# An edge convolution on one core: set-up reordered, table b with its own staging, 29 picked steps for 28

## The chip, the core and the metric

The program runs on one core of a Trainium2 chip. The metric is device time in microseconds (us), the median of several executions; lower is better. The engines are PE (matmul; PEld is its weight load), DVE (vector), ACT (scalar), POOL (GpSimd) and SP, which only issues transfers.

## What is computed

6250 nodes have 64 features; 200,000 edges are sorted by their target node `dst`. The features are normalised over the nodes (a batch norm), every edge gets a message from a small two-layer network, each node takes the maximum of its messages, and a layer norm closes it:

```python
mean, var = jnp.mean(x, axis=0), jnp.mean(jnp.square(x - mean), axis=0)
xn = (x - mean) * jax.lax.rsqrt(var + BN_EPS) * gamma + beta
xi, xj = xn[dst], xn[src]
feat = jnp.concatenate([xi, xj - xi], axis=-1)          # 128 wide
h = jax.nn.relu(feat @ W1 + b1)                         # HID = 128
msg = h @ W2 + b2
agg = jax.ops.segment_max(msg, dst, num_segments=N_NODES)
agg = jnp.where(jnp.isfinite(agg), agg, 0.0)
out = _layernorm(x + jax.nn.relu(agg), axis=-1)
```

## The kernel before

**Tables.** The batch norm is folded into W1. feat @ W1 is then a sum of one row of table a, for the edge's target, and one row of table b, for its source. Both tables have one row per node. Table a is written to `a_dram` as three bf16 parts of each fp32 value, table b to `b_dram` in fp32 (6250 rows of 512 bytes, 3.2 MB).

**The loop.** The edges lie in 98 windows of two steps each, so NI = 196 steps of 2 x 512 edges. In step k PE forms the hidden layer of step k (target rows by a one-hot product with `aw`, line 1207, and source rows), the messages of step k - 1 (line 1182), turns the running maxima of step k - 2 (line 1188) and picks the segments' last ones out (line 1226). DVE takes the running maximum along the edges (line 988). ACT evicts (lines 683, 688) and makes the one-hots of the windows (lines 640, 644).

**Three ways to get source rows.** The first NX = 12 gathered steps read x by index (POOL, line 494, 92 transfers). The others read table b by index: eight indirect transfers each (`gather_wide`, line 511), turned by PE in line 1197. PICKED = 28 steps gather nothing: their rows are selected by products with one-hots over all TN = 49 tiles of 128 nodes. DVE compares (line 916, one instruction per tile), PE multiplies (`wide`, line 1138, two products of 512 columns, and `narrow`, line 1145, two more), and the step takes the result in line 1214. A table `fill` spreads these PICKED x 49 tiles evenly over steps 2 to NI - 8, at most 9 in a step. `node_keys(m)` on ACT (line 633) needs segment m of `src`, broadcast by SP (`load_src(m)`, line 350); the second one, node_keys(1), is called in step 1.

**The set-up.** SP loads src's first block, x, dst and the rest of src. PE transposes x (line 1062), ACT copies it and sums (line 575). DVE reduces the sums (line 785), PE folds them, ACT squares (line 579), PE folds again, and DVE makes the scaled weights (lines 810 to 817). In between DVE makes the window keys and the steps of dst (lines 804 to 808). Table a is made in 13 banks of PSUM, two at a time, one from each half of the partitions of xt (`table_tiles`, line 1086). For each bank ACT copies the first bf16 part (line 596), DVE subtracts (line 823), ACT copies the second (line 602), DVE makes the third (line 829). SP stores every pair of banks from one of AS = 4 slots (line 377). Table b comes behind (line 1118), evicted by ACT (line 620) and DVE (line 855), and stored by SP (line 391). It is staged in xb's free units and in the slots of table a, so from the third group on it waits until table a's stores have left them. Then DVE makes bias1 (line 858) and the flag that says whether dst is in order (lines 860 to 876). On the flag all engines branch. SP then loads window 0's rows of table a, windows 1 to 3, and segment 1 of src.

Of the kernel before, what the change touches and what calls it, by code (L numbers as in the profile page):

```python
# [6 lines left out]
def edge_conv_program(nc, x, src, dst, gamma, beta, W1, b1, W2, b2, out):  # L7
# [13 lines left out]
    P = 128  # L21
# [29 lines left out]
    PICKED = 28  # L51
    REST = 8
    NX = 12
    NXB = 8
    NS = 4
# [54 lines left out]
    with ctx:  # L110
# [6 lines left out]
        def sem(name):  # L117
# [91 lines left out]
        b_st = [xb[:, NX // 2 + g, :, :, :] for g in range(2)] + \  # L209
            [a_slots[:, g, 0:TG * 2 * HID].rearrange("p (t h c) -> p t h c", t=TG, h=2) for g in (3, 0, 1, 2)] + [xb[:, NX // 2, :, :, :]]  # L210
# [48 lines left out]
        win_in, par_in = sem("win_in"), sem("par_in")  # L259
# [12 lines left out]
        b_ps, b_even, b_odd, b_first, b_out = sem("b_ps"), sem("b_even"), sem("b_odd"), sem("b_first"), sem("b_out")  # L272
# [48 lines left out]
        def _(sp):  # L321
# [63 lines left out]
            b_table = b_dram.rearrange("(p t) c -> p t c", t=TN)  # L385
            for g in range(AG):
                t0, t1 = 2 * g * TG, min(TN, 2 * g * TG + 2 * TG)
                sp.wait_ge(b_even, g + 1)
                sp.wait_ge(b_odd, min(g + 1, AU - AG))
                for p0, p1 in ((0, 112), (112, PN)):  # L390
                    sp.dma_start(b_table[p0:p1, t0:t1, :], b_st[g][p0:p1, :, :, :].rearrange("p t h c -> p (t h) c")[:, 0:t1 - t0, :])\
                        .then_inc(b_first if g == 0 else b_out, 16)
# [37 lines left out]
            with sp.If(windowed == 1):  # L430
# [4 lines left out]
                for w in range(1, NS):  # L435
                    load_window(w)
# [21 lines left out]
            with sp.Else():  # L458
                sp.wait_ge(xp_out, 16)
                sp.wait_ge(b_first, 32)  # L460
                sp.wait_ge(b_out, 32 * (AG - 1))
# [15 lines left out]
        def _(pool):  # L477
# [20 lines left out]
            def gather_wide(i):  # L498
                k = gathered[NX + i]
                u = wide_slot(i)  # L500
                if i == 0:
                    pool.wait_ge(b_first, 32)
                    pool.wait_ge(b_out, 32 * (AG - 1))
# [33 lines left out]
            with pool.Else():  # L537
                for u in range(NX):
                    pool.wait_ge(rows_in[u], landed(u))
# [12 lines left out]
        def _(act):  # L552
            act.wait_ge(pads_ready, 3)
# [4 lines left out]
            for h in range(2):  # L558
                act.dma_start(w_b[h * C:(h + 1) * C, :], W1[C:2 * C, :]).then_inc(par_in, 16)
                act.dma_start(gam[h * C:(h + 1) * C, :], gamma.rearrange("(c a) -> c a", a=1)).then_inc(par_in, 16)  # L560
                act.dma_start(bet[h * C:(h + 1) * C, :], beta.rearrange("(c a) -> c a", a=1)).then_inc(par_in, 16)
                act.dma_start(w_a[h * C:(h + 1) * C, :], W1[0:C, :]).then_inc(par_in, 16)
            act.dma_start(w2[:, :], W2).then_inc(par_in, 16)
            act.dma_start(b1c[:, :], b1.rearrange("(c a) -> c a", a=1)).then_inc(par_in, 16)
            act.dma_start(b2b[:, :], b2.rearrange("(a c) -> a c", a=1).to_broadcast([P, C])).then_inc(par_in, 16)
# [5 lines left out]
            act.activation(bn[:, 2:3], eps_col[:, :], ACT.Sqrt).then_inc(warm, 1)  # L571
# [13 lines left out]
            for g in range(4):  # L585
                x_hi_piece(g)
# [4 lines left out]
            def split_hi(u):  # L591
                n = unit_tiles(u)
                act.wait_ge(a_ps, u // 2 + 1)
# [19 lines left out]
            for g in range(AG):  # L613
                n = min(TG, TH - g * TG)
                act.wait_ge(b_ps, g + 1)
                if g >= 2:
                    act.wait_ge(a_out[(AG + g - 2) % AS], 32 * len(range((AG + g - 2) % AS, AG, AS)))
                if g == AG - 1:
                    act.wait_ge(b_first, 32)
# [32 lines left out]
            for g in range(4, XG):  # L652
                x_hi_piece(g)
# [95 lines left out]
        def _(dve):  # L749
# [33 lines left out]

            dve.wait_ge(xt_sb, AG)
# [15 lines left out]
            dve.wait_ge(par_in, 176)  # L800
            chain(dve.tensor_tensor(w_ab[:, :], w_a[:, :], w_b[:, :], ALU.subtract))

            dve.wait_ge(dst_in, 96)
            chain(dve.tensor_scalar(win_key[:, :], dst_r[:, :, 1:2].rearrange("w h a -> w (h a)"), -1.0, None, ALU.add))
            chain(dve.memset(win_key[0:1, 0:1], -1.0))
            for h in range(2):
                dve.tensor_scalar(keys[:, h, :], dst_r[:, h, 1:WE + 1], win_key[:, h:h + 1], None, ALU.subtract).then_inc(keys_ready, 1)
            dve.tensor_tensor(step[:, :, :], dst_r[:, :, 1:WE + 2], dst_r[:, :, 0:WE + 1], ALU.subtract).then_inc(step_ready, 1)
# [23 lines left out]
            def take_src(n):  # L832
                b0, b1 = SRC_GROUPS[n]
                dve.wait_ge(src_ps, n + 2)
                dve.tensor_copy(src_ix[:, b0:b1, :, :],
                                ps_src[(n + 1) % 2][:, 0:(b1 - b0) * 2 * SB].rearrange("p (b h q) -> p b q h", h=2, q=SB))\
                    .then_inc(src_ix_ready, 1)

            dve.wait_ge(step_ready, 1)
            dve.tensor_scalar(reset[:, :, :], step[:, :, 0:WE], SCALE, None, ALU.mult).then_inc(reset_ready, 1)  # L840
            split_rest(0)
            for u in range(AU):
                if u + 1 < AU:
                    split_rest(u + 1)
                if u == 0:
                    dve.wait_ge(src_in, 32)
                    dve.tensor_copy(src_f[:, :, 1:NB, :], src_tv[0:SB, :, 1:NB, :]).then_inc(src_f_ready, 1)
                split_lo(u)
                if u in (3, 5, 7):
                    take_src((u - 3) // 2)  # L850
            for g in range(AU - AG):
                dve.wait_ge(b_ps, g + 1)
                if g >= 2:
                    dve.wait_ge(a_out[(AG + g - 2) % AS], 32 * len(range((AG + g - 2) % AS, AG, AS)))
                dve.tensor_copy(b_st[g][0:PN, 0:TG, 1, :], ps_a[(2 * (AG + g) + 1) % 4][0:PN, :].rearrange("p (t c) -> p t c", c=HID))\
                    .then_inc(b_odd, 1)
            dve.wait_ge(bias_ps, 1)
            dve.tensor_tensor(bias1[:, :], ps_bias, b1c[:, :], ALU.add).then_inc(weights_ready, 1)
            dve.wait_ge(win_in, 32)
            chain(dve.memset(first_a[:, 0, 0:1], 0))  # L860
# [468 lines left out]
```

## Time and profile before

| | |
|---|---|
| median of 3 runs | 1714.1 us (1712.35 to 1714.42) |
| the profiled execution | 1719.49 us |
| its span | 1717.7 us |
| mean granted clock of PE | 0.979 |
| busy: PE, DVE, POOL, ACT | 93%, 75%, 75%, 51% of the span |
| moved by the DMA engines | 202.31 MB, mean 118 GB/s |

A row of the timeline begins with the start and the duration in us. Square brackets hold the idle time of the engine ahead of it and what ended it. A row of the chain gives start and duration of a piece of the path that ended last.

### The profile page before, as it was taken

The page shows a single profiled execution, that of the slowest core. Times are in us where ns is not written, and L with a number is a line of the kernel's source. Part 1 is how long each engine was busy: PE and PEld are TensorE (multiplying, and loading weights), DVE is VectorE, ACT ScalarE, POOL GpSimd, SP SyncE. Part 2 cuts the span into 40 slices and gives each one's busy share as a digit, 9 for nine tenths or more (in the row PEclk, how much of TensorE's full clock was granted, in tenths as well). Part 3 has the DMA queues.
Part 4 walks back from the last instruction along what each step waited for, and adds up shares of the span by engine and source line. Part 5 has one row for each costly group of instructions (what it writes and reads, how often), then busy time and mean ns, then how long its engine had stood idle before and what let it go on. Part 6 is the DMA issues. An engine that isn't in the chain of part 4 may idle for free.

```text
span 1717.7 us, 31624 instructions
## 1 busy us (share of the span) xinstructions
PE 1605.7 (93%) x12117; PEld 877.2 (51%) x12305; DVE 1291.8 (75%) x2061; ACT 871.6 (51%) x966; POOL 1285.6 (75%) x1356
## 2 busy tenths in 40 slices
PE   4579999999999999999999999999999999999984
PEld 3334555555555555555555555555555555555542
DVE  5558787787877877878778778788787787877843
ACT  4455554455455444555455445454455454555452
POOL 7777777777777777777777777777777777777774
PEclk9879999999999999999999999999999999999996
DMA  6744344444444444434444444454444544444331
GB/s 173 223 130 121 98 125 116 120 125 102 122 112 126 112 117 121 125 100 123 112 125 120 105 125 124 113 120 102 127 118 103 128 115 118 123 104 126 102 92 19
DMA packets 132832, 202.31 MB, mean 118 GB/s; under 512 B 74828, under 2 KB 76937, under 8 KB 132648
## 3 DMA queue, kind: packets, MB, share of 16 engines
q0 software_dynamic: 43440, 85.03, 24.0%
q1 hardware_dynamic: 87946, 115.04, 21.1%
q8 instruction: 97, 1.59, 0.4%
q10 hardware_dynamic: 1294, 0.20, 0.1%
q14 instruction: 55, 0.45, 0.1%
HBM read 189.19 MB, written 12.60 MB: 117 GB/s over the span
## 4 chain that ended last, share of the span: by engine, by line
PE 89%; ACT 3%; DVE 2%; issue 2%; SPq 1%; DMA 1%; ACTq 1%; POOLq 0%; POOL 0%; DVEq 0%
PE ps_g L1138 34%; PE ps_g L1145 17%; PE ps_mr L1182 11%; PE ps_h L1197 8%; PE ps_mr L1188 5%; PE ps_acc L1226 5%; PE ps_h L1207 5%; PE ps_h L1214 3%; DMA a_dram<-oh 1%; DMA src_t<-in_src 1%; PE ps_h L1216 1%; ACT hid L688 0%; DVE runmax L988 0%; ACT best L644 0%; ACT best L640 0%
## 5 line engine op out<-in xcount | busy, mean ns | idle before, releaser
L511 POOL DMA_INDIRECT xb<-b_dram,src_ix x1248 | 1181.8, 947 | 380.4 <-issue 378.9
L916 DVE TENSOR_SCALAR oh<-ps_k 128x1024 bf16<-128x1024 bf16 x1372 | 849.3, 678 | 1.0
L1138 PE MATMUL ps_g<-oh,xtab 128*128 128x512 bf16 x2556 | 587.2, 379 | 27.5 <-issue 26.2
L1138 PEld LDWEIGHTS ps_g<-oh,xtab 128*128 128x128 bf16 x2744 | 253.3, 98 | 347.9 <-issue 66.5
L683 ACT ACTIVATE best<-ps_mr 128x512 f32<-128x512 f32 x196 | 116.9, 596 | 538.8 <-PE ps_mr L1188 528.2
L1145 PE MATMUL ps_g<-oh,xtab 128*64 128x512 bf16 x2744 | 329.5, 379 | 0.8 <-DVE oh L916 0.8
L969 DVE TENSOR_TENSOR best<-ps_acc,last_key 128x336 f32<-128x336 f32 x196 | 99.0, 505 | 270.3 <-PE ps_mr L1188 267.0
L988 DVE TENSOR_TENSOR_SCAN runmax<-rb,runmax,ps_mr 128x512 f32<-128x512 bf16 x196 | 249.8, 1274 | 66.9 <-PE ps_mr L1182 65.1
L688 ACT ACTIVATE hid<-ps_h,bias 128x1024 f32<-128x1024 f32 x196 | 218.2, 1113 | 160.9 <-PE ps_h L1207 107.1
L1182 PE MATMUL ps_mr<-hid,w 128*64 128x512 f32 x784 | 215.5, 628 | 18.9 <-ACT best L683 17.7
L644 ACT ACTIVATE best<-best,ones 126x1024 bf16<-126x1024 bf16 x196 | 225.2, 1149 | 6.4
L640 ACT ACTIVATE best<-kb,minus_key 126x1024 bf16<-126x1024 bf16 x196 | 222.9, 1137 | 0.0
L1145 PEld LDWEIGHTS ps_g<-oh,xtab 128*64 128x64 bf16 x2744 | 148.5, 109 | 112.2 <-issue 11.9
L1226 PEld LDWEIGHTS ps_acc<-best 128*42 128x42 f32 x3136 | 117.4, 119 | 118.1 <-issue 107.1
L1197 PE MATMUL ps_h<-ident,xb 128*128 128x128 f32 x1248 | 164.2, 275 | 0.0
L1197 PEld LDWEIGHTS ps_h<-ident,xb 128*128 128x128 f32 x1248 | 142.9, 142 | 0.4 <-issue 0.3
L1226 PE MATMUL ps_acc<-best 128*42 128x65 f32 x3136 | 124.6, 221 | 1.4 <-ACT best L683 1.4
L1188 PE MATMUL ps_mr<-ident,runmax 128*128 128x128 f32 x784 | 120.5, 277 | 5.7 <-DVE runmax L988 5.7
L1188 PEld LDWEIGHTS ps_mr<-ident,runmax 128*128 128x128 f32 x784 | 96.1, 142 | 51.2 <-issue 13.1
L1207 PE MATMUL ps_h<-best,aw 126*128 126x512 bf16 x392 | 119.3, 385 | 1.0 <-ACT best L644 1.0
L494 POOL DMA_INDIRECT xb<-in_x,src_ix x92 | 91.0, 989 | 30.3 <-issue 27.7
L1182 PEld LDWEIGHTS ps_mr<-hid,w 128*64 128x64 f32 x784 | 39.2, 136 | 115.7 <-issue 84.7
(181 smaller groups left out, 538.4 us busy)
## 6 DMA issues: line engine op xcount, KB each, us to landing
kb<-keys_dram SPq DMA_DIRECT2D x98, 504.0 KB
rb<-reset_dram SPq DMA_DIRECT2D x98, 256.0 KB
xb<-b_dram,src_ix POOLq DMA_INDIRECT x1248
src_t<-in_src SPq DMA_DIRECT2D x56, 256.0 KB
aw<-a_dram SPq DMA_DIRECT2D x196, 31.5 KB
a_dram<-oh SPq DMA_DIRECT2D x6, 672.0 KB, 3.8
xwin<-xp_dram SPq DMA_DIRECT2D x196, 10.5 KB
out<-y SPq DMA_DIRECT2D x182, 10.5 KB
```

Of the source, the lines that this page charges most:

```text
L511: pool.indirect_dma_start(xb[:, u, t, h, :], None, b_dram[:, :], bass.IndirectOffsetOnAxis(ap=src_ix[:, b, q + t, h:h + 1], axis=0))\
L640: act.activation(onehot[:, k % 2, :, :], kb[0:SR, s, :].rearrange("p (h e) -> p h e", h=2)[:, :, i * GE:(i + 1) * GE], ACT.Abs, bias=minus ...
L644: act.activation(onehot[:, k % 2, :, :], onehot[:, k % 2, :, :], ACT.Relu, bias=ones[0:SR, 0:1], scale=-1.0).then_inc(onehot_ready, 1)
L688: act.activation(hid[:, k % 2, :, :], ps_h[:, :, :], ACT.Relu, bias=bias1[:, :]).then_inc(hid_sb, 1)
L916: dve.tensor_scalar(oh[0:PN, n % NOH, :], node_keys_ps, n % TN + 0.5, None, ALU.is_equal).then_inc(oh_ready, 1)
L988: dve.tensor_tensor_scan(runmax[:, (k - 1) % 2, :], rb[:, s, i * GE:(i + 1) * GE], ps_mr[:, :], runmax[:, k % 2, GE - 1:GE], ALU.add, ALU. ...
L1138: last = pe.matmul(ps_g[:, h, :], xtab[0:PN, t, 0:2, :].rearrange("p w c -> p (w c)"), oh[0:PN, n % NOH, h * GE:(h + 1) * GE], start=t == ...
L1145: pe.matmul(ps_g[h * C:(h + 1) * C, h, :], xtab[0:PN, n % TN, 2, :], oh[0:PN, n % NOH, h * GE:(h + 1) * GE], start=False, stop=False)
L1182: last = pe.matmul(ps_mr[h * C:(h + 1) * C, :], w2[:, :], hid[:, j % 2, h, :], start=True, stop=True)
L1188: last = pe.transpose(ps_mr[:, t * P:(t + 1) * P], runmax[:, j % 2, t * P:(t + 1) * P], ident[:, :])
L1197: last = pe.matmul(ps_h[:, h, t * P:(t + 1) * P], xb[:, u, t, h, :], ident[:, :], is_transpose=True, start=t == 0, stop=False)
L1226: last = pe.matmul(ps_acc[h * 64:h * 64 + SL, p * C1:(p + 1) * C1], pick[:, j % 2, t * 2 + h, :], rows[:, j % 2, t * 2 + h, :], start=(i = ...
```

## The change

1. PICKED is 29. `fill`, `picked` and `gathered` follow: 1421 tiles for 1372, 155 steps that gather from table b for 156.
2. ACT issues four parameter transfers first (both halves of the partitions in one), then the load of its table, then the two reads of `first_a`. w2, b1 and b2 are issued behind the squares, with a semaphore of their own.
3. DVE makes keys, steps and most of the flag ahead of the reduction of x's sums, and the resets and src's indices ahead of the variance.
4. PE makes table a bank by bank (`table_unit`), each behind the release of the bank four before it; ps_order comes early.
5. Table b is staged in xb's units 6, 7, 4 and 5, in one slot of table a (the last, for group 4) and in kb's slots 3 and 2.
6. SP stores table b inside the branch, behind window 0's table and window 1, and waits for it before windows 2 and 3.
7. POOL gathers 8 steps of x ahead of the branch, and the other 4 behind it, when table b has landed, since its staging lies in their buffers.

```diff
-    PICKED = 28
+    PICKED = 29
+    NFIRST = 8
...
-        b_st = [xb[:, NX // 2 + g, :, :, :] for g in range(2)] + \
-            [a_slots[:, g, 0:TG * 2 * HID].rearrange("p (t h c) -> p t h c", t=TG, h=2) for g in (3, 0, 1, 2)] + [xb[:, NX // 2, :, :, :]]
+        b_st = [xb[:, u, :, :, :] for u in (NX // 2, NX // 2 + 1, NX // 2 - 2, NX // 2 - 1)] + \
+            [a_slots[:, AS - 1, 0:TG * 2 * HID].rearrange("p (t h c) -> p t h c", t=TG, h=2)] + \
+            [kb[:, u, :].bitcast(f32).rearrange("p (t h c) -> p t h c", t=TG, h=2) for u in (NS - 1, NS - 2)]
...
                 load_table(0)
-                for w in range(1, NS):
+                load_window(1)
+                b_table = b_dram.rearrange("(p t) c -> p t c", t=TN)
+                for g in range(AG):
+                    t0, t1 = 2 * g * TG, min(TN, 2 * g * TG + 2 * TG)
+                    sp.wait_ge(b_even, g + 1)
+                    sp.wait_ge(b_odd, min(g + 1, AU - AG))
+                    for p0, p1 in ((0, 112), (112, PN)):
+                        sp.dma_start(b_table[p0:p1, t0:t1, :], b_st[g][p0:p1, :, :, :].rearrange("p t h c -> p (t h) c")[:, 0:t1 - t0, :])\
+                            .then_inc(b_out, 16)
+                sp.wait_ge(b_out, 32 * AG)
+                for w in range(2, NS):
                     load_window(w)
                 load_src(1)
...
             pool.wait_ge(src_ix_ready, 2)
-            for g in range(NX):
+            for g in range(NFIRST):
                 gather(g)
             pool.wait_ge(flag_ready, 1)
             windowed = pool.value_load(in_order[0:1, 0:1], min_val=0, max_val=1)
             with pool.If(windowed == 1):
                 pool.wait_ge(src_ix_ready, 5)
+                pool.wait_ge(b_out, 32 * AG)
+                for g in range(NFIRST, NX):
+                    gather(g)
...
+            act.dma_start(w_b[:, :], twice(W1, C * HID, HID)).then_inc(par_in, 16)
+            act.dma_start(w_a[:, :], twice(W1, 0, HID)).then_inc(par_in, 16)
+            act.dma_start(gam[:, :], twice(gamma, 0, 1)).then_inc(par_in, 16)
+            act.dma_start(bet[:, :], twice(beta, 0, 1)).then_inc(par_in, 16)
...
-            def table_tiles(g):
-                q0, q1 = g * TG, min(TH, g * TG + TG)
-                if g >= 2:
-                    pe.wait_ge(a_lo, 2 * g - 2)
+            def table_unit(u):
+                g, h = divmod(u, 2)
+                q0, q1 = g * TG, min(TH, g * TG + TG) - (1 if h and g == AG - 1 else 0)
+                if u >= 4:
+                    pe.wait_ge(a_lo, u - 3)
                 for q in range(q0, q1):
-                    for h in range(min(2, TN - 2 * q)):
-                        last = pe.matmul(ps_a[(2 * g + h) % 4][0:PN, (q - q0) * HID:(q - q0 + 1) * HID],
-                                         xt[h * C:(h + 1) * C, q * PN:(q + 1) * PN], w_ab[h * C:(h + 1) * C, :], start=True, stop=True)
+                    last = pe.matmul(ps_a[u % 4][0:PN, (q - q0) * HID:(q - q0 + 1) * HID],
+                                     xt[h * C:(h + 1) * C, q * PN:(q + 1) * PN], w_ab[h * C:(h + 1) * C, :], start=True, stop=True)
                 last.then_inc(a_ps, 1)
```

The order of SP's queue around the branch. Before, the last stores of table b stand ahead of the flag (line 394), then come window 0's rows of table a (`aw`) and the keys of window 1 (`kb`):

```order
L391 DMA b_dram<-oh 16x1024
L391 DMA b_dram<-xb 112x128
L391 DMA b_dram<-xb 16x128
L394 TENSOR_LOAD in_order
L394 ISA x2
L430 COMPARE_AND_BRANCH
L397 TENSOR_LOAD first_a
L406 ISA
L406 DMA aw<-a_dram 126x128
```

In the changed kernel the branch comes right behind the last store of table a, and the 14 stores of table b lie between the resets (`rb`) of window 1 and the keys of window 2:

```order
L379 DMA a_dram<-oh 16x384
L388 TENSOR_LOAD in_order
...
L400 DMA aw<-a_dram 126x128
L367 DMA kb<-keys_dram 126x2048
...
L372 DMA rb<-reset_dram 128x1x1024
L436 DMA b_dram<-xb 112x1024
...
L436 DMA b_dram<-kb 112x128
L436 DMA b_dram<-kb 16x128
L367 DMA kb<-keys_dram 126x2048
```

So the stores of table b moved behind two loads and a branch, and two windows and src's segment stand behind them.

The order on DVE around the reduction of x's sums (`best<-best 128x1`), before:

```order
L782 TENSOR_TENSOR best<-ident 128x64 x2
L785 TENSOR_REDUCE best<-best 128x1
L787 TENSOR_SCALAR best<-ps_g 128x1
...
L801 TENSOR_TENSOR w_ab<-w_a,w_b 128x128
L804 TENSOR_SCALAR win_key<-dst_r 98x2
L805 MEMSET win_key 1x1
L807 TENSOR_SCALAR hid<-dst_r,win_key 98x1024 x2
L808 TENSOR_TENSOR step_t<-dst_r 98x2050
L810 TENSOR_SCALAR bn<-ps_g 128x1
```

And in the changed kernel:

```order
L783 TENSOR_TENSOR best<-ident 128x64 x2
L786 TENSOR_SCALAR win_key<-dst_r 98x2
L787 MEMSET win_key 1x1
L789 TENSOR_SCALAR hid<-dst_r,win_key 98x1024 x2
L790 TENSOR_TENSOR step_t<-dst_r 98x2050
L792 MEMSET first_a 1x1
L793 CAST first_f<-first_a 1x198
...
L804 TENSOR_SCALAR order<-first_f 1x1
L806 TENSOR_REDUCE best<-best 128x1
```

Keys, steps and 12 small instructions of the flag moved ahead of the reduction, with the waits for dst and for first_a.

## Rows read from the trace of the kernel before

**Rows 1.** The page's table of busy time: us, share of the span, instructions

```profile
PE 1605.7 (93%) x12117; PEld 877.2 (51%) x12305; DVE 1291.8 (75%) x2061; ACT 871.6 (51%) x966; POOL 1285.6 (75%) x1356
```

**Rows 2.** The page's chain that ended last, by line

```profile
PE ps_g L1138 34%; PE ps_g L1145 17%; PE ps_mr L1182 11%; PE ps_h L1197 8%; PE ps_mr L1188 5%; PE ps_acc L1226 5%; PE ps_h L1207 5%; PE ps_h L1214 3%; DMA a_dram<-oh 1%; DMA src_t<-in_src 1%; PE ps_h L1216 1%; ACT hid L688 0%; DVE runmax L988 0%; ACT best L644 0%; ACT best L640 0%
```

**Rows 3.** Windows: length, busy PE, PEld, DVE, ACT, POOL, PEclk, DMA, GB/s

```profile
400.00:600.00 200.00, 196.40 (x1519) 106.90 (x1542) 159.56 (x248) 104.64 (x110) 151.22 (x161) 1.00 0.46 117
```

**Rows 4.** Timeline of POOL: the 61st, the 93rd and the last gather

```profile
83.99 0.94 POOL L494 DMA_INDIRECT xb<-in_x,src_ix  x1 [0.30 <-issue]
...
124.13 0.94 POOL L511 DMA_INDIRECT xb<-b_dram,src_ix  x1 [0.30 <-issue]
...
1685.13 0.94 POOL L511 DMA_INDIRECT xb<-b_dram,src_ix  x1 [0.30 <-issue]
```

**Rows 5.** Timeline of PE: first transposes of x, first and last of gathered rows

```profile
7.70 1.11 PE L1062 MATMUL ps_x<-ident,late 128*128 128x128 f32 x4 [3.35 <-DMA late<-in_x]
...
201.78 1.04 PE L1197 MATMUL ps_h<-ident,xb 128*128 128x128 f32 x8
...
1694.32 1.79 PE L1197 MATMUL ps_h<-ident,xb 128*128 128x128 f32 x8
```

**Rows 6.** Timeline of PE: message products that bound steps of 9, 8, 9 tiles

```profile
1007.23 1.08 PE L1182 MATMUL ps_mr<-hid,w 128*64 128x512 f32 x4
...
1016.37 1.08 PE L1182 MATMUL ps_mr<-hid,w 128*64 128x512 f32 x4
...
1024.86 1.08 PE L1182 MATMUL ps_mr<-hid,w 128*64 128x512 f32 x4
...
1053.29 1.08 PE L1182 MATMUL ps_mr<-hid,w 128*64 128x512 f32 x4 [0.21 <-ACT best L683]
...
1063.55 1.08 PE L1182 MATMUL ps_mr<-hid,w 128*64 128x512 f32 x4
```

**Rows 7.** The chain up to 200 us: start, us, what

```profile
92.69 11.15 DMA src_t<-in_src
...
109.37 3.66 PE ps_g L1138 x13
```

**Rows 8.** Timeline of DVE in the set-up

```profile
18.85 0.16 DVE L785 TENSOR_REDUCE best<-best 128x1 f32<-128x7 f32 x1 [12.59 <-ACT best L575]
...
21.53 0.23 DVE L804 TENSOR_SCALAR win_key<-dst_r 98x2 f32<-98x2 int32 x1
...
25.45 0.15 DVE L810 TENSOR_SCALAR bn<-ps_g 128x1 f32<-128x1 f32 x1
...
29.50 0.70 DVE L823 TENSOR_TENSOR ps_x<-ps_x,oh 128x512 f32<-128x512 f32 x1 [1.30 <-ACT oh L596]
30.11 0.69 DVE L823 TENSOR_TENSOR ps_mr<-ps_mr,oh 128x512 f32<-128x512 f32 x1
...
54.15 0.28 DVE L829 TENSOR_TENSOR oh<-ps_x,oh 128x128 bf16<-128x128 f32 x1
...
68.58 0.06 DVE L860 MEMSET first_a<- 1x1 int32 x1
...
71.21 0.14 DVE L872 TENSOR_SCALAR order<-first_f 1x1 f32<-1x1 f32 x1
```

**Rows 9.** Groups of PE's instructions, 26 to 29.1 us: busy us, mean ns

```profile
L1086 PE MATMUL ps_mr<-w_ab,best 64*128 64x128 f32 x8 | 2.1, 438 | 0.0
```

**Rows 10.** Timeline of SP's queue: start, us of issue

```profile
59.39 2.78 SPq L391 DMA_DIRECT2D b_dram<-xb  x4
...
71.29 1.90 SPq L391 DMA_DIRECT2D b_dram<-xb  x2
...
76.76 0.32 SPq L365 DMA_DIRECT2D kb<-keys_dram  x1
...
79.55 0.48 SPq L365 DMA_DIRECT2D kb<-keys_dram  x1
```

**Rows 11.** Waits of all engines from 100 us on: us in total, times, longest

```profile
ACT best L633 <- DMA src_t<-in_src: 10.6, 1, 10.6
```

More of the change, by code:

```diff
@@ L537, in _ @@
             with pool.Else():
-                for u in range(NX):
+                for u in range(NFIRST):
                     pool.wait_ge(rows_in[u], landed(u))
@@ L651, in _ @@
             node_keys(0)
-            for g in range(4, XG):
+            for g in range(1, XG):
                 x_hi_piece(g)
@@ L782, in _ @@
                 dve.tensor_tensor(fold[:, h * C:(h + 1) * C], ident[:, 0:C], ident[:, C:P], ALU.add).then_inc(fold_sum_ready, 1)
+            dve.wait_ge(dst_in, 96)
+            chain(dve.tensor_scalar(win_key[:, :], dst_r[:, :, 1:2].rearrange("w h a -> w (h a)"), -1.0, None, ALU.add))
+            chain(dve.memset(win_key[0:1, 0:1], -1.0))
+            for h in range(2):
+                dve.tensor_scalar(keys[:, h, :], dst_r[:, h, 1:WE + 1], win_key[:, h:h + 1], None, ALU.subtract).then_inc(keys_ready, 1)
+            dve.tensor_tensor(step[:, :, :], dst_r[:, :, 1:WE + 2], dst_r[:, :, 0:WE + 1], ALU.subtract).then_inc(step_ready, 1)
+            dve.wait_ge(win_in, 32)
+            chain(dve.memset(first_a[:, 0, 0:1], 0))
+            chain(dve.tensor_copy(first_f[:, :, :], first_a[:, :, :]))
+            dve.sem_inc(firsts_ready, 1)
+            chain(dve.tensor_copy(first_o[:, :, :], first_a[:, :, :]))
+            chain(dve.tensor_copy(first_o[:, 1, 0:1], first_a[:, 0, NW:NW + 1]))
+            chain(dve.tensor_tensor(span[:, :, :], first_f[:, :, 1:NW + 1], first_f[:, :, 0:NW], ALU.subtract))
+            chain(dve.tensor_reduce(order[:, 0:1], span[:, :, :].rearrange("a h w -> a (h w)"), AX.X, ALU.max))
+            chain(dve.tensor_scalar(order[:, 1:2], order[:, 0:1], -1.0, float(SL - 1), ALU.mult, ALU.add))
+            chain(dve.tensor_scalar(order[:, 0:1], dst_r[0:1, 1, GE:GE + 1], -1.0, -1.0, ALU.mult, ALU.add))
+            chain(dve.tensor_tensor(order[:, 2:3], order[:, 0:1], first_f[:, 0, NW:NW + 1], ALU.add))
+            chain(dve.tensor_scalar(order[:, 0:1], first_f[:, 0, LB - 1:LB], -1.0, -float(SL), ALU.mult, ALU.add))
+            chain(dve.tensor_tensor(order[:, 3:4], order[:, 0:1], first_f[:, 0, NW:NW + 1], ALU.add))
+            chain(dve.tensor_scalar(order[:, 4:5], first_f[:, 1, LB - 1:LB], -1.0, float(N - SL), ALU.mult, ALU.add))
             dve.wait_ge(xt_sb, AG)
@@ L799, in _, with take_src @@
             dve.tensor_scalar(minus_key[0:SR, :], slot_key[0:SR, :], -1.0, None, ALU.mult).then_inc(cols_ready, 1)
-            dve.wait_ge(par_in, 176)
+            dve.wait_ge(par_in, 64)
             chain(dve.tensor_tensor(w_ab[:, :], w_a[:, :], w_b[:, :], ALU.subtract))
[L803 to L808, printed above, removed]
+            dve.wait_ge(step_ready, 1)
+            dve.tensor_scalar(reset[:, :, :], step[:, :, 0:WE], SCALE, None, ALU.mult).then_inc(reset_ready, 1)
+            def take_src(n):
+                b0, b1 = SRC_GROUPS[n]
+                dve.wait_ge(src_ps, n + 2)
+                dve.tensor_copy(src_ix[:, b0:b1, :, :],
+                                ps_src[(n + 1) % 2][:, 0:(b1 - b0) * 2 * SB].rearrange("p (b h q) -> p b q h", h=2, q=SB))\
+                    .then_inc(src_ix_ready, 1)
+            dve.wait_ge(src_in, 32)
+            dve.tensor_copy(src_f[:, :, 1:NB, :], src_tv[0:SB, :, 1:NB, :]).then_inc(src_f_ready, 1)
             dve.wait_ge(var_ps, 1)
@@ L876, in _ @@
             dve.tensor_scalar(in_order[:, :], order[:, 6:7], 0.0, None, ALU.is_ge).then_inc(flag_ready, 1)
+            for g in range(AU - AG):
+                dve.wait_ge(b_ps, g + 1)
+                if g == 4:
+                    dve.wait_ge(a_out[AS - 1], 32)
+                dve.tensor_copy(b_st[g][0:PN, 0:TG, 1, :], ps_a[(2 * (AG + g) + 1) % 4][0:PN, :].rearrange("p (t c) -> p t c", c=HID))\
+                    .then_inc(b_odd, 1)
+            dve.wait_ge(late_in, 48)
+            dve.wait_ge(bias_ps, 1)
+            dve.tensor_tensor(bias1[:, :], ps_bias, b1c[:, :], ALU.add).then_inc(weights_ready, 1)
             chain(dve.memset(ps_acc[:, 0:GE - SL], 0.0))
```

116 lines of the change are left out of this document (32 added, 84 removed).

## The prediction

> **What bounds the kernel now.** I read the table of busy time first, then the chain of waits, then single stretches. PE is busy for 1605.7 of 1717.7 us; POOL's 1285.6 us come with a gap of 0.30 us ahead of each gather, so it issues almost without a break too [rows 1, 4]. The two must be told apart, since the change adds work to PE and takes some from POOL. The chain that ended last runs 89% over PE, and its two longest pieces are the selection products of lines 1138 and 1145 [rows 2]. In the middle of the run PE is busy 196.40 of 200 us at a granted clock of 1.00, the 2.4 GHz level [rows 3]. What decides is the distance between a gather and its use: the first gather of b_dram starts at 124.13 us, the last at 1685.13 [rows 4]; PE turns the first such rows at 201.78 and the last at 1694.32 [rows 5]. A lead of 77.7 us has shrunk to 9.2 us at the end of the 156 steps and is not used up. So PE bounds the loop, and POOL has at the end 9.2 us left, less the time in which the last gather lands.
>
> **Term 1: one more picked step.** PICKED 29 for 28 adds TN = 49 tiles of selection: 49 comparisons on DVE, 98 wide and 98 narrow products on PE. Their price on PE is in the step periods. From one message product (line 1182) to the next, a step with 9 tiles takes 16.37 − 7.23 = 9.14 us, one with 8 takes 8.49 (1016.37 to 1024.86) [rows 6]. One tile is 0.65 us, 49 are 31.9 us. The step itself changes kind: with 9 tiles a picked one took 1053.29 to 1063.55, 10.26 us, against 9.14 for a gathered one [rows 6], which is 1.1 us more. Together +33.0 us, all of it on the path, because PE has no wait in the loop that they could fill. DVE gets 49 comparisons more; it is busy 75% [rows 1] and has room. POOL loses eight gathers at 0.94 and 0.30 us, 10 us, off the path [rows 4].
>
> **Term 2: when the selection can start.** PE is saturated only from 109.37 us, the first selection [rows 7]. What releases it is late: ACT's second node_keys waits for the second broadcast of src, whose transfer ends at 103.8 (92.69 + 11.15) [rows 7]. Everything that the set-up gains counts only so far as this transfer lands earlier. I follow it.
>
> Keys and flag move ahead of the reduction of line 785 on DVE. They are 4.0 us (line 804 at 21.53 to line 810 at 25.45) plus 12 small instructions from 68.58 to 71.35, 2.8 us [rows 8]. DVE must now wait for dst and for first_a, and behind DVE's wait stand the mean, the squares and the whole table. The trace of before has no such wait: dst was there by 21.53, and it lies behind x in SP's queue, whose first use on PE is at 7.70 [rows 5]. Between those ends I take 16, near the later one, since dst has x's 1.6 MB ahead of it. Then the reduction comes at 22.8 instead of 18.85 [rows 8], 4 us late; about one us comes back, as line 810 no longer stands behind the keys. Earliest dst: no delay. Latest: 9 us. ACT starts its copies earlier (six issues instead of thirteen ahead of them), but the wait on DVE takes that back. The three late issues lie behind the squares.
>
> Table a, bank by bank: between its first and last DVE instruction lie 24.9 us now, for 26 of about 0.6 us (29.50 to 30.11) and three copies of src's indices of the same size, 17.4 us of work [rows 8]. If DVE becomes the limit, the last one ends at 32 + 17.4, about 49.5, against 54.4. PE must deliver a bank in 1.2 us for that. The trace shows the first two banks, eight products, in 2.1 us when the halves alternate [rows 9]; a bank alone is between half of that and all of it. I take the near end, 1.1 us, because the nearest row, four fp32 products of 128 columns that don't alternate, has 1.11 us (line 1062) [rows 5]. The Trainium skill (TensorEngine Tiling (Array Packing), section Key Properties) says that different tiles of the array run loads and products in parallel, and the alternating halves 0 to 63 and 64 to 127 are such tiles. By that rule a bank alone takes as long as the pair, the table ends at about 56, and the sum is 6 us higher.
>
> Table b has staging of its own, so its wait for stores of table a falls away: from the table's end to bias1, just ahead of 68.58, lie 14 us before [rows 8]; I take 11.5, so bias1 comes at 61. SP then does some 13 us earlier what it did before from just ahead of 76.76 on [rows 10]: window 0's rows and window 1. But the 14 stores of b, issued from 59.39 to 73.19 [rows 10], now come behind these: from about 66 to 78, and SP waits until they land, about 80. From the keys of window 1 (76.76) to src's landing (103.8) are 27.1 us; window 1's own 2.8 us (to 79.55) go off [rows 7, 10], 24.3 are left. That gives src at 104. I take 101, a little earlier, because the stores of b are then out of the way of windows 2 and 3. The gain is 3 us. Ends: the loop could start 10 us earlier (ACT's and DVE's work between bias1 and the loop stays) and the stall of 10.6 us [rows 11] vanish, 21 us at most; or the later ends of dst and of the banks add up, 6 us lost.
>
> **Edits that cost nothing.** POOL now stops after 60 gathers, which end at 84 (32 are left from 83.99 to 124.13 [rows 4]); b has landed by then, and if not, POOL has its 9.2 us of lead, PE's 33 and its own 10 before it would matter. kb as staging delays only windows 2 and 3, which SP loads later anyway. The copies of x to bf16 (11 pieces after node_keys for 9 before, 0.3 us each) are ACT's, before the loop.
>
> **Sum.** The profiled execution took 1719.5 (span 1717.7 and 1.8 around it). 1719.5 + 33.0 − 3 = 1749.5. It ran 5.4 us over the median of the runs shown, 1714.1; I carry that off and forecast **1744 us**, 1.7% slower.
>
> **The rivals.**
> 1. *Faster: the gathers are the bound* and PE's business is slack. Then eight gathers less at 1.25 us give 1714 − 10 = 1704 us. For it: POOL's unbroken issue and only 9 us of lead at the end. Against: the lead is above zero to the last use and PE is full at a clock of 1.00. It decides from the point where the lead reaches zero. Chance 0.10, as I may misread a stream of modelled ends.
> 2. *The stall goes fully:* src's broadcast is in place when ACT wants it. 1714 + 33 − 21 = 1726 us. For it: 3.2 MB of b may drain while the windows are issued. Against: SP waits for them in between. Chance 0.14.
> 3. *The set-up gets longer:* a bank alone takes 2.1 us like the pair [rows 9], or dst lands near 21. For it: the halves that alternate may run together. Against: line 1062's 1.11 us. 1714 + 33 + 6 = 1753 us. Chance 0.15.
> 4. *Gains and losses cancel* to within 0.2%: the first selection would have to come at 76 (109.4 − 33). Chance 0.03.
>
> **How the numbers follow.** The forecast has 0.58. Its own range is 1738 to 1750: src landing 4 us either side of 101, and 0.01 us per tile. The range of 8 in 10 takes in rivals 2 and 3: 1725 to 1753. A measurement can tell about 0.2%, 3.4 us, from no change. Faster by more than that: 0.10; within it: 0.03; slower by more: 0.87.
>
> **What would show it.** Step periods unchanged per tile (9.14, 8.49 us) and 1421 comparisons for 1372; the lead of the last gather about 40 us; first selection at 103 to 110; the stall of ACT on src longer than before, since the loop starts earlier; table a over in some 18 us. I am wrong if PE waits on gathers anywhere, if a tile costs less than 0.4 us, or if the first selection comes before 85 us.

## The result and the profile after

The changed kernel takes 1760.7 us (median of 8 runs, 1759.0 to 1762.9) against 1714.4 for the kernel before on the same chip (8 runs, 1712.4 to 1719.5). The ratio is 1.0266 (95% interval 1.0253 to 1.0278): slower by 2.7%, outside the range of the prediction. The profiled execution took 1762.9 us, with a span of 1761.1 and a mean granted clock of 0.982; the span before was 1717.7, at 0.979. So the medians are 46.3 us apart and the profiles 43.4.

The page's table of busy time (us, share of the span, instructions), to be set beside [rows 1], and its chain by line, beside [rows 2]:

```profile
PE 1640.3 (93%) x12309; PEld 895.8 (51%) x12497; DVE 1317.9 (75%) x2111; ACT 873.3 (50%) x968; POOL 1278.7 (73%) x1348
...
PE ps_g L1139 33%; PE ps_g L1146 17%; PE ps_mr L1183 10%; PE ps_h L1198 7%; PE ps_mr L1189 5%; PE ps_acc L1227 5%; PE ps_h L1208 4%; PE ps_h L1215 3%; DVE oh L917 2%; DVE runmax L989 1%; ACTq L561 1%; DMA a_dram<-oh 1%; DMA src_t<-in_src 1%; SPq L436 1%; PE ps_h L1217 1%
```

PE does 34.6 us more, POOL 6.9 less, and the chain still runs over PE's two lines of selection. New in it are `ACTq L561` and `SPq L436`, an issue of ACT and one of SP: both lie in the set-up. The windows view, beside [rows 3] (length, busy PE, PEld, DVE, ACT, POOL, granted clock, DMA share, GB/s), shows the loop as full as before:

```profile
400.00:600.00 200.00, 196.67 (x1488) 106.17 (x1510) 155.87 (x244) 98.76 (x104) 151.56 (x160) 1.00 0.46 114
```

The step periods, from the timeline of PE, answer to [rows 6]: 8.49 us for a gathered step with 8 tiles, 10.26 for a picked and 9.14 for a gathered one with 9.

```profile
1005.08 1.08 PE L1183 MATMUL ps_mr<-hid,w 128*64 128x512 f32 x4
1013.57 1.08 PE L1183 MATMUL ps_mr<-hid,w 128*64 128x512 f32 x4
...
1051.14 1.08 PE L1183 MATMUL ps_mr<-hid,w 128*64 128x512 f32 x4 [0.21 <-ACT best L684]
1061.40 1.08 PE L1183 MATMUL ps_mr<-hid,w 128*64 128x512 f32 x4
1070.54 1.08 PE L1183 MATMUL ps_mr<-hid,w 128*64 128x512 f32 x4
```

The last gather (timeline of POOL) and the last turning of gathered rows (timeline of PE), beside [rows 4, 5], are now 50.2 us apart instead of 9.2, and PE waits for no gather in the whole trace:

```profile
1690.45 0.94 POOL L510 DMA_INDIRECT xb<-b_dram,src_ix  x1 [0.30 <-issue]
```

```profile
1740.64 1.09 PE L1198 MATMUL ps_h<-ident,xb 128*128 128x128 f32 x8
```

The surprise is ahead of the loop. The chain in order of time (start, us, what), beside [rows 7]:

```profile
4.26 12.70 ACTq L561
...
62.82 10.54 DMA a_dram<-oh
...
89.46 4.74 DMA b_dram<-kb
100.13 3.29 SPq L352
103.47 10.23 DMA src_t<-in_src
113.72 1.15 ACT best L634
...
119.24 3.33 PE ps_g L1139 x13
```

The first selection starts at 119.24 us, 9.9 later than before, where the prediction had it 3 earlier. The rest of the span splits at the first message product behind the last selection, 1659.91 us before and 1706.23 now. From the first selection to there the loop takes 1550.5 us before and 1587.0 now, 36.4 more. From there on all kernels of this document have the same 231 instructions on PE, and yet the time differs. The windows view has it, for the kernel before, for the changed one and for before29, an experiment further down:

```profile
1659.91:1717.70 57.79, 30.58 (x231) 18.52 (x230) 18.37 (x32) 20.30 (x25) 30.77 (x28) 0.71 0.15 30
```

```profile
1706.23:1761.10 54.87, 27.86 (x231) 17.41 (x230) 18.37 (x32) 20.30 (x25) 10.98 (x7) 0.79 0.06 5
```

```profile
1697.47:1749.50 52.03, 24.04 (x231) 14.71 (x230) 18.87 (x32) 20.41 (x25) 10.99 (x7) 0.84 0.06 5
```

In these three the stretch takes longer the lower its granted clock is. So the 43.4 us are 9.9 from the set-up, 36.4 from the loop and 2.9 back from an end at a higher clock. Without that luck of the one execution it would be 46.3, which is also the distance of the medians. The larger part of the miss is in the set-up, a smaller one in the loop. The timeline of ACT shows where the loss of the set-up begins:

```profile
0.77 1.18 ACTq L558 DMA_DIRECT2D w_b<-in_L_gnn_W  x1
1.97 0.55 ACTq L559 DMA_DIRECT2D w_a<-in_L_gnn_W  x1
2.55 1.68 ACTq L560 DMA_DIRECT2D gam<-in_L_gnn_gamma  x1
4.26 12.70 ACTq L561 DMA_DIRECT2D bet<-in_L_gnn_beta  x1
...
21.52 0.60 ACT L576 ACTIVATE best<-ps_x 128x512 f32<-128x512 f32 x1 [2.79 <-issue]
```

The issue of `bet`, one fp32 value for each of 128 partitions, keeps ACT's queue for 12.70 us, and the first copy of x comes at 21.52. DVE in the set-up, beside [rows 8]:

```profile
19.63 0.17 DVE L786 TENSOR_SCALAR win_key<-dst_r 98x2 f32<-98x2 int32 x1 [11.25 <-DMA dst_r<-in_dst]
...
26.55 0.14 DVE L804 TENSOR_SCALAR order<-first_f 1x1 f32<-1x1 f32 x1
27.22 0.16 DVE L806 TENSOR_REDUCE best<-best 128x1 f32<-128x7 f32 x1 [0.52 <-ACT best L576]
...
36.97 0.70 DVE L849 TENSOR_TENSOR ps_x<-ps_x,oh 128x512 f32<-128x512 f32 x1 [2.42 <-ACT oh L599]
...
58.81 0.28 DVE L855 TENSOR_TENSOR oh<-ps_x,oh 128x128 bf16<-128x128 f32 x1
...
67.17 0.15 DVE L877 TENSOR_TENSOR bias<-ps_g,b1c 128x1 f32<-128x1 f32 x1
...
94.22 0.69 DVE L901 COPY ps_k<-best 128x512 f32<-128x512 f32 x1 [18.81 <-DMA b_dram<-kb]
```

DVE waits 11.25 us for dst, then keys and flag take it to 26.7, and ACT's last sum comes just after. Both held the reduction of line 806, one behind the other. The queue of SP, beside [rows 10]:

```profile
74.19 0.92 SPq L400 DMA_DIRECT2D aw<-a_dram  x2
75.15 0.39 SPq L367 DMA_DIRECT2D kb<-keys_dram  x1
...
78.04 6.18 SPq L436 DMA_DIRECT2D b_dram<-xb  x8
84.74 1.52 SPq L436 DMA_DIRECT2D b_dram<-oh  x2
86.36 3.90 SPq L436 DMA_DIRECT2D b_dram<-kb  x4
94.22 0.32 SPq L367 DMA_DIRECT2D kb<-keys_dram  x1
```

Window 0's rows of table a can't be read before a_dram's stores have landed, at 73.36 (62.82 + 10.54). Before, SP issued the 14 stores of b over that time, from 59.39 to 73.19 [rows 10]; the chain of the kernel before has a_dram's landing at 67.19:

```profile
55.67 11.52 DMA a_dram<-oh
...
87.69 4.95 SPq L350
```

Now they come behind it, to 90.26, and SP then stands until they have landed, at 94.20. The second broadcast of src comes behind all of this. From the keys of window 1 to this broadcast SP took 10.9 us before (76.76 to 87.69) and takes 25.0 now (75.15 to 100.13). In the 25.0 are 16.2 for b's stores and their landing (78.04 to 94.22).

### The profile page after: what moved, and what is told of

Same layout as the page of the kernel before. It is cut to its first block, busy times and chain, and to the rows that moved or that the text cites. A ratio compares the mean times of both kernels' runs of the same rounds, so it can differ in the third digit from the quotient of the medians.

```text
span 1761.1 us, 32047 instructions
## 1 busy us (share of the span) xinstructions
PE 1640.3 (93%) x12309; PEld 895.8 (51%) x12497; DVE 1317.9 (75%) x2111; ACT 873.3 (50%) x968; POOL 1278.7 (73%) x1348
## 4 chain that ended last, share of the span: by engine, by line
PE 86%; DVE 4%; ACT 3%; issue 3%; SPq 2%; DMA 1%; ACTq 1%; POOLq 0%; POOL 0%; DVEq 0%
PE ps_g L1139 33%; PE ps_g L1146 17%; PE ps_mr L1183 10%; PE ps_h L1198 7%; PE ps_mr L1189 5%; PE ps_acc L1227 5%; PE ps_h L1208 4%; PE ps_h L1215 3%; DVE oh L917 2%; DVE runmax L989 1%; ACTq L561 1%; DMA a_dram<-oh 1%; DMA src_t<-in_src 1%; SPq L436 1%; PE ps_h L1217 1%
## 5 line engine op out<-in xcount | busy, mean ns | idle before, releaser
L917 DVE TENSOR_SCALAR oh<-ps_k 128x1024 bf16<-128x1024 bf16 x1421 | 878.1, 677 | 1.0
L1139 PE MATMUL ps_g<-oh,xtab 128*128 128x512 bf16 x2654 | 608.4, 379 | 27.3 <-issue 25.9
L1139 PEld LDWEIGHTS ps_g<-oh,xtab 128*128 128x128 bf16 x2842 | 262.8, 98 | 358.1 <-issue 65.1
L684 ACT ACTIVATE best<-ps_mr 128x512 f32<-128x512 f32 x196 | 116.9, 596 | 576.6 <-PE ps_mr L1189 573.1
L1146 PE MATMUL ps_g<-oh,xtab 128*64 128x512 bf16 x2842 | 340.1, 379 | 1.0 <-DVE oh L917 1.0
L1146 PEld LDWEIGHTS ps_g<-oh,xtab 128*64 128x64 bf16 x2842 | 154.4, 109 | 118.2 <-issue 12.3
```

What stands on the lines that cost most here:

```text
L917: dve.tensor_scalar(oh[0:PN, n % NOH, :], node_keys_ps, n % TN + 0.5, None, ALU.is_equal).then_inc(oh_ready, 1)
L1139: last = pe.matmul(ps_g[:, h, :], xtab[0:PN, t, 0:2, :].rearrange("p w c -> p (w c)"), oh[0:PN, n % NOH, h * GE:(h + 1) * GE], start=t == ...
L1146: pe.matmul(ps_g[h * C:(h + 1) * C, h, :], xtab[0:PN, n % TN, 2, :], oh[0:PN, n % NOH, h * GE:(h + 1) * GE], start=False, stop=False)
```

## The experiments

Each kernel ran on the same chip beside the kernel before. "First selection" is the start of the first wide product of the loop in the timeline of PE, "loop" the time from there to the first message product behind the last selection, and "end" the rest of the span. The last column is the distance from the last gather's issue to the last turning of gathered rows.

| kernel | median us | ratio, 95% | span | first selection | loop | end | last lead |
|---|---|---|---|---|---|---|---|
| before | 1714.4 | | 1717.7 | 109.4 | 1550.5 | 57.8 | 9.2 |
| after | 1760.7 | 1.0266, 1.0253 to 1.0278 | 1761.1 | 119.2 | 1587.0 | 54.9 | 50.2 |
| after28 | 1727.4 | 1.0046, 1.0033 to 1.0060 | 1726.0 | 117.4 | 1550.8 | 57.7 | 6.7 |
| before29 | 1756.8 | 1.0228, 1.0207 to 1.0249 | 1749.5 | 108.9 | 1588.6 | 52.0 | 47.4 |
| before27 | 1723.4 | 1.0036, 1.0024 to 1.0047 | 1721.6 | 109.6 | 1556.5 | 55.5 | 3.7 |
| after_par | 1760.4 | 1.0239, 1.0216 to 1.0263 | 1759.1 | 114.8 | 1588.9 | 55.3 | 50.2 |
| after_src | 1745.1 | 1.0177, 1.0159 to 1.0195 | 1741.8 | 102.7 | 1586.9 | 52.2 | 30.1 |
| after_pairs | 1762.6 | 1.0268, 1.0253 to 1.0283 | 1761.2 | 116.9 | 1589.0 | 55.3 | 50.2 |
| after_keys | 1758.0 | 1.0238, 1.0220 to 1.0255 | 1755.7 | 110.7 | 1587.3 | 57.7 | 46.7 |
| before_src | 1714.4 | 0.9987, 0.9978 to 0.9997 | 1714.6 | 98.0 | 1559.5 | 57.1 | 3.4 |
| best28 | 1717.0 | 1.0005, 0.9993 to 1.0018 | 1716.3 | 96.0 | 1563.1 | 57.2 | 3.3 |
| best29 | 1741.8 | 1.0140, 1.0116 to 1.0163 | 1740.6 | 97.1 | 1587.2 | 56.3 | 38.6 |

The medians of the kernel before were 1717.8 us beside after28, before29, before27 and after_par, 1716.6 beside the next four and 1715.8 beside the last two. So two kernels of different sets are compared below by ratio, median and span together. A span is that of one execution. It carries a few us of chance from the granted clock, in "end" (52.0 to 57.8 us for the same instructions on PE; in before27, before_src and best28 with a wait for a gather among them) and in the first steps of the loop: 14 wide products there take 3.13 us in after_src and 4.56 in after_par (rows below).

### after28 and before29: the picked step alone

```diff
-    PICKED = 29
+    PICKED = 28
```

and in the kernel before the reverse. Expected of after28:

> The changed kernel with 28 picked steps, the rest of the change kept. Theory (an added picked step costs PE 33 us, the set-up costs the other 10): about 1727 to 1729 us, still slower than before by some 12 us, with the first selection near 119 us as in the changed kernel. Rival (the gathers restarting late behind table b, not PE, set the end): no more than 10 us off the changed kernel's 1761, or slower than it, since eight gathers come back.

Expected of before29:

> The kernel before with 29 picked steps, nothing else changed. Theory: +33 us of selection on PE, so 1747 us, and the last gather is used some 50 us after it is issued, against 9 before. Rival (the picked step is cheap, and the whole loss is the set-up): within 10 us of 1714.

In its loop the picked step costs 36.4 us (after against before) or 36.2 (after against after28); before29 has 38.1, with a lower clock in its first steps. From the fourth message product of the trace to the end of the loop, all of it at a clock of 1.00, it is 1534.3 and 1534.2 us with 28 steps and 1570.5 to 1571.1 in all seven kernels with 29. That is 36.1 to 36.9 us. At the end of the kernel it is 33.3 us by the medians of after and after28 (37.7 by the ratios, 35.1 by the spans) and 39.0 by the medians of before29's set. Its spans have only 31.8, since the lone profiled execution of before29 was the fastest of its four and had the shortest end of all. So 36 us, where the expectations had 33; before29's median of 1756.8 lies 10 us over the expected 1747, in part for that reason. The rival that PE's work was slack and the gathers the bound is refuted, and so is the one that the picked step is cheap. The rest of the change alone is after28 against before: 9.6 us by the medians and 8.3 by the spans, and its loop starts 8.1 us later.

Where do three us more than 49 x 0.65 + 1.1 come from? Mostly from the steps with few tiles. The table `fill` of the kernel before has four steps with two tiles and none with one; that of the changed kernel has four with two and three with one. All of these take 4.89 us (one of them in the timeline of PE):

```profile
1374.43 1.08 PE L1183 MATMUL ps_mr<-hid,w 128*64 128x512 f32 x4
...
1379.32 1.08 PE L1183 MATMUL ps_mr<-hid,w 128*64 128x512 f32 x4 [0.47 <-ACT best L684]
```

By 0.65 us a tile it would be 4.6 us with two tiles and 3.9 with one. PE waits at their ends for ACT's eviction, 0.21 us behind a step of two tiles ([rows 6], at 1053.29) and 0.47 behind this one with a single tile. The three steps with one tile come to some 2.8 us over the linear price; the rest is not followed further.

### before27: where the bound passes to POOL

```diff
-    PICKED = 28
+    PICKED = 27
```

> The kernel before with 27 picked steps. Theory: PE has 33 us less to do but only 9 us of lead are left, and POOL gets eight gathers (10 us) more. The bound passes to POOL: last gather at about 1695, end near 1722 to 1728, PE waiting on gathers in the last part of the run. Rival (PE bounds whatever the number, the lead is an artefact): 1681 us.

PE is rid of a picked step and the kernel gets 5.5 us slower (medians; 3.9 by the spans). The waits of all engines from 1000 us on (total, times, longest) show PE on gathers, which it never is with 28 steps in the kernel before:

```profile
PE ps_h L1197 <- DMA xb<-b_dram,src_ix: 28.7, 14, 4.1
```

The lead at the end is 3.7 us. So there is a floor of the lead at 3 to 4 us, and the 9.2 us before were about all there was to use: 28 is where the two engines balance. The loss is small, because only POOL's eight gathers more (10 us) count, and 5.5 us of them come out of the lead; a step too many costs 36. The rival, 1681 us, is refuted.

### after_par: the weights' transfers half by half again

```diff
-            act.dma_start(bet[:, :], twice(beta, 0, 1)).then_inc(par_in, 16)
+                act.dma_start(bet[h * C:(h + 1) * C, :], beta.rearrange("(c a) -> c a", a=1)).then_inc(par_in, 16)
```

and so for `w_b`, `w_a` and `gam` (eight transfers in a loop over h, line 822 waits for 128). Their order changes too: bet is the third of each half. It is also the base of the next three.

> The changed kernel, with the four parameter transfers that fill both halves in one (outer dimension 2) written as eight, one for each half. Theory (the transfer of bet kept ACT's queue for 12.7 us and so held up the copies of x): ACT's issues take some 6 us in all, the reduction on DVE comes at about 23 to 24 instead of 27.2, and the end is 3 to 6 us earlier than in the changed kernel, 1755 to 1758. Rival (ACT's queue was blocked by the load on all DMA engines, not by the form): the queue is blocked as long, no change, 1761.

The timeline of ACT shows the queue free:

```profile
4.62 0.65 ACTq L561 DMA_DIRECT2D bet<-in_L_gnn_beta  x1
5.30 0.62 ACTq L562 DMA_DIRECT2D w_a<-in_L_gnn_W  x1
...
9.08 0.60 ACT L577 ACTIVATE best<-ps_x 128x512 f32<-128x512 f32 x1 [1.42 <-PE ps_x L1064]
```

ACT's first copy comes at 9.08 instead of 21.52, but the reduction only at 23.57 instead of 27.22, because DVE now waits for dst and then makes keys and flag (chain in order of time):

```profile
6.71 9.91 DMA dst_r<-in_dst
...
99.00 10.70 DMA src_t<-in_src
...
114.90 4.56 PE ps_g L1140 x14
```

The first selection is 4.4 us earlier. At the end it is 4.6 us by the ratios, 2.0 by the spans and 0.4 by the medians, and the intervals overlap. By the spans less is left than the 4.4, as the loop takes 1.9 us longer in after_par; its first steps ran at a lower clock. That the queue was held by these four issues is shown, and that it cost 4.4 us at the loop's start; the expected 3 to 6 us at the end of the kernel are not resolved.

### after_src: src's broadcast ahead of b's stores

```diff
                 load_window(1)
+                load_src(1)
                 b_table = b_dram.rearrange("(p t) c -> p t c", t=TN)
```

and not behind `load_window(3)`.

> The changed kernel with the eight parameter transfers, and with segment 1 of src loaded right behind window 1, ahead of table b's stores and of windows 2 and 3. Theory (the first selection waits for src, and src waits for table b to land and for two windows): ACT's stall of 15 us on src is gone, the first selection moves from 115 to about 99, where DVE's wait for table b sets it, and the run ends 14 to 17 us earlier, near 1744. Rival (the loop's start is held by something else, or the time comes back later in the run): less than 5 us earlier.

The first selection comes 12.1 us earlier, at 102.7 and not at the 99 expected, and the end 10.6 (ratio), 15.3 (median) or 17.3 us (span). What the span has over 12.1 lies in the stretches that differ by their clock: 2.0 us in the loop and 3.2 in the end. No wait on `src_t` is left among those of the first 130 us; its place is taken by the one behind it, DVE on b's landing:

```profile
DVE ps_k L902 <- DMA b_dram<-kb: 20.9, 1, 20.9
```

and the chain runs over it:

```profile
88.53 4.41 DMA b_dram<-kb
92.97 0.70 DVE ps_k L902
...
102.80 3.13 PE ps_g L1140 x14
```

So what lay ahead of src's broadcast set the loop's start: b's stores, their landing and windows 2 and 3. The run does not separate them. By SP's rows of the changed kernel the first two are 16.2 us and the windows 5.9 (94.22 to 100.13). Not all of it can be gained, because the landing of b, for which DVE waits, comes next.

### after_pairs: table a two banks at a time

```diff
-                for q in range(q0, q1):
-                    last = pe.matmul(ps_a[u % 4][0:PN, (q - q0) * HID:(q - q0 + 1) * HID], ...
+                for q in range(q0, q1):
+                    for h in range(min(2, TN - 2 * q)):
+                        last = pe.matmul(ps_a[(2 * g + h) % 4][0:PN, (q - q0) * HID:(q - q0 + 1) * HID], ...
```

> The changed kernel with the eight parameter transfers, and with table a's banks multiplied two at a time from alternating halves, as before. Theory (a bank alone takes PE the 2.07 us of a pair, so making the banks one by one costs PE twice the time, but each bank starts earlier): a pair takes 2.1 us again, table a's span on DVE stays within 3 us of the 22 us of the changed kernel, either way, and the end moves by no more than 3 us. Rival (PE's serial banks are what stretches table a, DVE alone would need 17.4 us): the span falls to 18 us and the end by 4 us.

From the first split to the end of table a DVE takes 23.8 us (33.62 to 57.40), against 22.1 bank by bank (33.47 to 55.58 in after_par). The first selection is 2.1 us later, the end 2 to 5 (5.0 by the ratios, more than the 3 expected). The bank-by-bank order gains, though less than forecast; the rival, that making the banks one by one is what stretches the table, is refuted. What PE takes for one stands in the timeline of PE in the changed kernel:

```profile
38.83 2.07 PE L1087 MATMUL ps_k<-w_ab,best 64*128 64x128 f32 x8
```

The eight records are four fp32 products, one bank alone, and they take 2.07 us; [rows 9] shows one of two banks whose halves alternate, and both together took 2.1 us. Where a bank follows one of the other half at once, they overlap in part: the first two took 3.1 us (34.26 to 37.32). PE was not all of it either. Behind the first split DVE waited 5.2 us in the table, each time for ACT's copy, and ACT for PE, which also has the transposes of src between the banks.

### after_keys: keys and flag behind the reduction again

```diff
-            dve.wait_ge(dst_in, 96)
...
-            dve.wait_ge(win_in, 32)
...
             dve.wait_ge(xt_sb, AG)
```

The keys stand behind the weights' difference as before, the flag behind table a.

> The changed kernel with the eight parameter transfers, and with keys and flag back behind the reduction of x's sums (the flag behind table a). Theory (DVE's wait for dst held the reduction back until 23.6): the reduction comes at about 16.5 to 17, the squares follow at 18.5, and table a starts 5 us earlier; the end gains 3 to 5 us on the kernel with only the eight transfers (1760): 1755 to 1757. Rival (dst or x come late anyway and the table starts no earlier): no gain.

The reduction on DVE comes at 16.39 instead of 23.57, the first split at 28.88 instead of 33.47:

```profile
16.39 0.16 DVE L787 TENSOR_REDUCE best<-best 128x1 f32<-128x7 f32 x1 [10.25 <-ACT best L577]
...
28.88 0.70 DVE L836 TENSOR_TENSOR ps_x<-ps_x,oh 128x512 f32<-128x512 f32 x1 [2.40 <-ACT oh L600]
```

The loop starts 4.1 us earlier, and the end moves by 3.4 us (span), 2.3 (median) or not at all (ratio): at the end the gain is not resolved. Against the 18.85 of [rows 8] the reduction is 2.5 us earlier, with ten issues ahead of ACT's copies instead of thirteen. That this is the reason is likely, but no run has it alone.

### before_src, best28, best29: an earlier loop with 28 steps and with 29

before_src is the kernel before with `load_src(1)` ahead of windows 1 to 3. best29 is after_keys with the early `load_src(1)`; best28 is that with PICKED 28.

> The kernel before (28 picked steps) with segment 1 of src loaded ahead of windows 1 to 3. Theory (the stall of 10.6 us on src delays PE, but of the 9.2 us of lead only what lies above the 7.5 to 8 us seen with 27 picked steps can be used): first selection some 8 to 10 us earlier, at 100, PE waits on gathers near the end, and the run gains 0 to 3 us on the kernel before. Rival (PE alone bounds): the run gains the full 8 to 10 us.

> The changed kernel with 28 picked steps, eight parameter transfers, keys and flag back behind the reduction, and segment 1 of src loaded ahead of table b's stores. Theory (with 28 steps the gathers are the floor, POOL stops for table b for 3 to 10 us, and PE's head start is taken back by waits on gathers): first selection near 97 to 100, PE waits on gathers in the second half, and the end lies within 5 us of the kernel before's 1716. Rival (PE bounds to the end): 1745 less 33 less 3, so 1709.

> The same with 29 picked steps. Theory: PE bounds, with 40 us of lead left at the end, so keys and flag back behind the reduction add what they gave alone (2 to 4 us) to the gain of the early src: 1741 to 1743. Rival (the gains of src and of the keys go through the same wait for table b on DVE and don't add): 1745, as with the early src alone.

With 29 steps 5.6 us of earlier start give 6.3 by the ratios, 3.3 by median and 1.2 by span (best29 against after_src); the span of best29 has an end 4.1 us longer. With 28 steps they are lost. before_src starts the loop 11.4 us earlier and ends 2.2 us earlier (ratio 0.9987, the only one here below one, and only just); best28 starts 13.3 earlier and ends where the kernel before ends. Their loops are 8.9 and 12.6 us longer than the one before. In both PE waits on gathers late in the run. First before_src, then best28, waits from 1000 us on:

```profile
PE ps_h L1197 <- DMA xb<-b_dram,src_ix: 9.0, 6, 2.6
```

```profile
PE ps_h L1199 <- DMA xb<-b_dram,src_ix: 12.7, 7, 4.3
```

Their last leads are 3.4 and 3.3 us, the floor of before27 (3.7, and not the 7.5 to 8 that the expectation names). With 28 steps the set-up can give only the lead above that floor, some 6 us; a faster set-up pays only with less work for POOL beside it, and a picked step, 36 us of PE for 10 of POOL, is too coarse a unit for that.

## Why the prediction was wrong

**What bounds the kernel: right.** The lead, 9.2 us at the end and not used up, was read correctly as what keeps PE the bound. before27, before_src and best28 put a number to "less the time in which the last gather lands": 3.3 to 3.7 us.

**Term 1: right in mechanism, too small by some 3 us.** +33.0 us was forecast and the loop took 36.4 more. The periods of full steps did not move. What failed is *"One tile is 0.65 us, 49 are 31.9 us"*: a price from steps of 8 and 9 tiles holds down to three, but a step with one tile takes the 4.89 us of one with two, and 29 picked steps make three of them. Less the set-up, the spans have 43.4 − 9.9 = 33.5 us. That this is so near 33.0 is luck: the profiled execution after had an end 2.9 us shorter, at a higher clock. The lead of the last gather was put at about 40 us and is 50.2: PE uses it 46.3 us later than before, POOL issues it 5.3 us later.

**Term 2: wrong in sign.** 3 us of gain were forecast, 9.9 of loss came: 12.9 us of the miss. Its steps, us from the start:

| | before | forecast | after |
|---|---|---|---|
| dst there for DVE | by 21.5 | 16 | 19.6 |
| reduction | 18.85 | 22.8 | 27.22 |
| first split | 29.50 | 32 | 36.97 |
| table a over | 54.4 | 49.5 | 59.1 |
| bias1 | just ahead of 68.6 | 61 | 67.2 |
| b landed | | 80 | 94.2 |
| src landed | 103.8 | 101 | 113.7 |
| first selection | 109.4 | 106 | 119.2 |

- *"ACT starts its copies earlier (six issues instead of thirteen ahead of them)"* is the first step that failed. It counted issues and took them to be alike. The four new ones are not: 1.18, 0.55, 1.68 and 12.70 us. Together with dst, 3.6 us later than taken, the reduction came 4.4 us late and the first split 5.0. With the old transfers dst was there at 16.65, near the forecast's 16 (after_par).
- *"I take the near end, 1.1 us"* for a bank alone: it took 2.07. The value was taken from transposes of full 128 rows, and the row that was really near was the pair's. The table lasted 22.1 us, not 17.4: DVE did not become the limit, but waited 5.2 us for ACT, and ACT for PE. The Trainium skill (TensorEngine Tiling (Array Packing), section Key Properties) has different tiles run loads and products in parallel, by which a bank alone costs what the pair does. The trace agrees, 2.07 against 2.1 us.
- *The stores of b "from about 66 to 78"*: they ran from 78.0 to 90.3. The step let SP go on from bias1, and left out that SP waits ahead of window 0 for a_dram's stores. In this trace these landed 14.3 us after table a was over (73.36 less 59.1). b's 14 stores, of which before some eight us lay in this waiting time, now lie behind it whole. With their landing they put 16.2 us ahead of src's broadcast, the dearest part; taking the broadcast out from behind them and windows 2 and 3 gave 12.1 us.
- The last two legs, from b landed to src landed and on to the first selection, were sized at 21 and 5 us and were 19.5 and 5.5.

**Edits that cost nothing: right in effect, not in detail.** b had not landed when POOL asked: it stood from 85.1 to 94.97, 9.9 us. But the lead covers it: PE never waits for a gather. With 28 steps it nearly ran out: after28's last lead is 6.7 us, against a floor of 3.3 to 3.7.

**The rivals.** What happened is the third, a longer set-up, by both of its mechanisms (a bank in 2.07 us, dst at 19.6); it had 0.15, was priced at 6 us of loss where 9.9 came, and lacked ACT's queue and SP's order. Rival 2 put the start of the loop 21 us earlier; the earliest start of any run here, best28's, is 13.3 earlier.

**The sum.** Between 1744 and 1760.7 lie 16.7 us: 12.9 from term 2, 3.4 from term 1, and 0.3 because the median before was 1714.4 and not 1714.1. To carry off the 5.4 us by which the profiled execution lay above its median was sound. The own range of 1738 to 1750 was too narrow for a sum over a chain of waits, some of which the trace of the kernel before could not show.

## What to carry to other kernels

Read what each issue costs its engine, not how many there are: four transfers in place of eight lost 12 us of ACT's time. Before moving stores behind a point in a queue, ask what the queue waits for at this point: issues that stood in a waiting time were free and are not free behind it. A price per unit taken from full steps may not hold for nearly empty ones. Spans of single executions are compared stretch by stretch, as the same instructions at another granted clock are some us off. Where two engines are in balance, find out which one the coarse knob loads before using it to pay for a gain elsewhere.

## What was unexpected of the hardware

- The issue of a transfer of 128 single fp32 values with an outer dimension of two held ACT's queue for 12.70 us, right behind another of the same form (1.68 us); per half of 64 partitions each took 0.57 to 0.65 us. The Trainium skill (DMA: Bandwidth & Descriptors, section "Why a DMA increments its semaphore by 16 and not by 1") says that a transfer issued this way runs on as many engines, up to 16, as divide the slowest dimension of both sides, which for two is two. A queue that backs up over few engines would fit the row; the trace doesn't show how the transfers were split, so the cause is argued, not shown.
- In the same kernel the first part of x reached PE at 11.96 us, and at 7.70 before; with the old transfers (after_par) it was back at 7.93. So the four transfers went with slower ones elsewhere as well.
- The same 231 instructions of PE behind the last selection took from 52.0 us at a mean granted clock of 0.84 (before29) to 57.8 at 0.71 (before).
- Four fp32 products of 64 rows into one bank take as long as eight that alternate between the two halves of the array: 2.07 and 2.1 us.
